# Attention pass of a two-layer GNN: order of ScalarE's copies within a batch

## The diff under test

The state scan now posts its semaphore after each half. ScalarE begins a batch by waiting for both scans of the former batch, then sets `keep_features` and the gates, turns the next queries, and only then copies the second state half of the former batch and posts `stb_set`. The first half is copied in its own batch as soon as its scan has ended. The last batch copies its second half at once.

```diff
+            def turn_states(n, k, half):
+
+                act.wait_ge(state_s, n * 2 + half + 1)
+                return nc.scalar.copy(stb[k][:, :, half * HF:(half + 1) * HF].rearrange("p b f -> p f b"),
+                                      sums_flat[:, half * HF * B:(half + 1) * HF * B].rearrange("p (f b) -> p f b", b=B))
+
             def batch_b(i, first):
                 for k in range(2):
                     n = i * 2 + k
+                    if not (first and k == 0):
+                        act.wait_ge(state_s, n * 2)
+                        settle(act)
+                    keep_features(n + 1, 1 - k)
                     gates(n + 1, 1 - k)
-                    keep_features(n + 1, 1 - k)
                     if not last_batch(n):
...
                         turn_queries(1 - k)
                         nc.scalar.copy(idx[k][:], src_all[:, bass.ds((n + 2) * B, B)]).then_inc(idx_set, 1)
+                    if not (first and k == 0):
+                        turn_states(n - 1, 1 - k, 1).then_inc(stb_set, 1)
                     act.wait_ge(dif_s, n + 1)
...
-                    act.wait_ge(state_s, n + 1)
-                    for half in range(2):
-                        done = nc.scalar.copy(stb[k][:, :, half * HF:(half + 1) * HF].rearrange("p b f -> p f b"),
-                                              sums_flat[:, half * HF * B:(half + 1) * HF * B].rearrange("p (f b) -> p f b", b=B))
-                        if half == 0 and last_batch(n):
-                            act.wait_ge(chunk_s, 4)
-                            nc.scalar.activation(weight, masked, ACT.Exp, scale=SCALE).then_inc(chunk_act, 1)
-                    done.then_inc(stb_set, 1)
+                    turn_states(n, k, 0)
+                    if last_batch(n):
+                        act.wait_ge(chunk_s, 4)
+                        nc.scalar.activation(weight, masked, ACT.Exp, scale=SCALE).then_inc(chunk_act, 1)
+                        turn_states(n, k, 1).then_inc(stb_set, 1)
...
-                if half == 1:
-                    done.then_inc(state_s, 1)
+                done.then_inc(state_s, 1)
```

## The computation

```python
e = jnp.sum(q[d_all] * k[s_all], axis=-1) / np.sqrt(HD).astype(np.float32)
m = jax.lax.stop_gradient(jax.ops.segment_max(e, d_all, num_segments=n))
p = jnp.exp(e - m[d_all])
z = jax.ops.segment_sum(p, d_all, num_segments=n)
alpha = p / z[d_all]
agg = jax.ops.segment_sum(alpha[:, :, None] * v[s_all], d_all, num_segments=n)
```

## The kernel as it stood

| what | value |
|---|---|
| median of 3 runs | 5314.37 us (5314.19 to 5321.09) |
| profiled execution, own time | 5309.9 us |
| its span | 5308.3 us |
| VectorE busy | 2853.8 us (54%) |
| ScalarE busy | 2110.1 us (40%) |
| GpSimd busy | 3536.6 us (67%) |
| L1617 on VectorE, idle before it | 205.3 us, of it 198.9 released by ScalarE L1047 |
| L1081 on ScalarE, idle before it | 801.9 us, of it 652.8 released by VectorE L1743 |
| HBM traffic over the span | 152 GB/s |

### One profiled run, no edit

One profiled execution on the slowest core, in us unless ns is written; L12 is line 12 of the kernel. 1 busy time (PEld: TensorE's weight loads), 2 busy tenths in 40 slices (PEclk: granted clock), 3 DMA queues, 4 the chain that ended last, 5 costly groups with the idle time before them and its releaser, 6 DMA issues.

```text
span 5308.3 us, 21845 instructions
## 1 busy us (share of the span) xinstructions
PE 502.0 (9%) x2377; PEld 349.3 (7%) x2377; DVE 2853.8 (54%) x4386; ACT 2110.1 (40%) x2140; POOL 3536.6 (67%) x3610
## 2 busy tenths in 40 slices
PE   4510000000000000000088000000000000000007
PEld 2300000000000000000066000000000000000004
DVE  7728888888888888888777222222222222222222
ACT  3414444444444444444367343333333333333321
POOL 4666666666666666666443677777777777777755
PEclk8755555555555555555589555555555555555557
DMA  9985555555555555555455232222222222222223
GB/s 364 376 301 175 195 191 186 195 194 194 195 192 193 179 190 192 195 192 187 134 114 112 89 106 94 94 94 94 94 94 90 90 94 94 94 95 94 94 82 118
DMA packets 235482, 816.45 MB, mean 154 GB/s; under 512 B 67005, under 2 KB 93789, under 8 KB 185242
## 3 DMA queue, kind: packets, MB, share of 16 engines
q0 software_dynamic: 143232, 344.58, 23.4%
q1 hardware_dynamic: 77464, 457.58, 22.2%
q10 hardware_dynamic: 14722, 13.70, 0.8%
HBM read 455.00 MB, written 354.21 MB: 152 GB/s over the span
## 4 chain that ended last, share of the span: by engine, by line
POOL 30%; issue 23%; DVE 15%; DVEq 9%; ACT 8%; PE 6%; DMA 4%; ACTq 3%; another core or an unknown queue 2%; SPq 1%; POOLq 0%
POOL arena L635 30%; DVE ps L1727 4%; DVE arena L1743 4%; DMA q_edges<-arena 3%; ACT ps L1047 3%; DVEq L1769 3%; DVE ps L1623 3%; ACTq L1066 2%; PE ps L1314 2%; DVEq L1710 2%; ACT arena L1042 2%; PE ps L1303 2%; ACT arena L1081 1%; DVEq L1715 1%
## 5 line engine op out<-in xcount | busy, mean ns | idle before, releaser
L635 POOL DMA_INDIRECT arena<-h_tab,idx x1568 | 1606.2, 1024 | 581.2 <-issue 561.7
L635 POOL DMA_INDIRECT arena<-kv_tab,idx x1568 | 1481.9, 945 | 736.0 <-issue 635.3
L1920 DVE SCALAR_TENSOR_TENSOR ps<-arena,keep,ps 128x128 f32<-128x128 f32 x97 | 42.4, 438 | 1671.0 <-issue 1378.3
L1185 ACT COPY ps<-arena 128x2048 f32<-128x2048 f32 x97 | 347.9, 3587 | 952.7 <-DMA arena<-h_tab,idx 952.7
L1081 ACT COPY arena<-arena 128x1024 f32<-128x1024 f32 x196 | 360.4, 1935 | 801.9 <-DVE arena L1743 652.8
L1198 ACT COPY arena<-arena 128x2048 f32<-128x2048 f32 x97 | 354.2, 3652 | 402.2 <-DVE arena L1927 232.5
L1623 DVE TENSOR_TENSOR_SCAN ps<-arena,ps 128x256 f32<-128x256 f32 (+2 forms) x584 | 502.9, 861 | 0.3
L1743 DVE TENSOR_TENSOR_SCAN arena<-arena,ps 128x1024 f32<-128x1024 f32 x196 | 445.7, 2274 | 10.3 <-issue 3.5
L1927 DVE TENSOR_TENSOR_SCAN arena<-arena,ps 128x1024 f32<-128x1024 f32 x194 | 433.1, 2274 | 7.5 <-issue 0.4
L1047 ACT COPY ps<-arena 128x1024 f32<-128x1024 f32 x196 | 361.3, 1876 | 10.1 <-DMA arena<-q_edges 4.0
L635 POOL DMA_INDIRECT arena<-states,node_idx x196 | 193.4, 987 | 149.9 <-issue 63.7
(11 more groups left out here) (249 smaller groups left out, 2477.3 us busy)
## 6 DMA issues: line engine op xcount, KB each, us to landing
states<-arena SPq DMA_DIRECT2D x98, 1152.0 KB
q_edges<-arena SPq DMA_DIRECT2D x98, 1024.0 KB
arena<-q_edges SPq DMA_DIRECT2D x98, 1024.0 KB
states<-arena SPq DMA_DIRECT2D x98, 1024.0 KB
arena<-kv_tab,idx POOLq DMA_INDIRECT x1568
arena<-h_tab,idx POOLq DMA_INDIRECT x1568
kv_tab<-arena ACTq DMA_DIRECT2D x14, 896.0 KB
arena<-kv_tab SPq DMA_DIRECT2D x14, 448.0 KB
```

What stands on the lines that cost most here:

```text
L635: pool.indirect_dma_start(to, None, tab, bass.IndirectOffsetOnAxis(ap=at, axis=0)).then_inc(done, 16)
L1185: nc.scalar.copy(rows_now, rows[k].rearrange("p b f -> p f b")).then_inc(rows_turned, 1)
```

## On the chip

About level: a run takes 0.47% more time than it did.

| | before | changed |
|---|---|---|
| median | 5320.26 us (8 runs) | 5346.61 us (8 runs, 5339.56 to 5349.78) |
| ratio | | 1.0047, 95% interval 1.0036 to 1.0058 |
| span of the profiled execution | 5308.3 us | 5335.6 us |
| attention pass, us a batch, from the first to the last of the 98 `zrun` scans (L1764, now L1771) | 22.64 | 22.89 |
| undisturbed batch | 22.13 | 19.92 |

The kernel is slower by 0.47%. Nearly the whole loss lies in the attention pass: 0.25 us on 97 steps is 24 us, of 26 us in the medians.

A forecast was written before the change was run, and what follows sets the result against it. VectorE was taken to set the attention pass's pace at 22.61 us a batch, GpSimd next; 20.5 us, 2.1 less on 97 batches, gives 204 us, so 5314 becomes about 5112 us, range 5080 to 5185.

The forecast's parts named there:

- The wait for the queries: Attention pass: VectorE's one wait, 2.16 us a batch for the turned queries, removed by starting the turn 2.3 us earlier.
- The step that failed: Attention pass: with most scattered VectorE pauses staying and GpSimd level with VectorE, a batch takes 20.5 us, 2.1 less.
- the next limit: Attention pass: GpSimd's own period of 20.1 to 20.2 us a batch, level with VectorE's 20.0 us, bounds it after the change.
- fixed tax: Attention pass: some 0.5 us a batch of scattered VectorE issue pauses, most of which was to stay.
- The way to the other side: Attention pass: later store and query load slow each other, queries come 2.5 us late, about 5350 us; slower had chance 0.03.

## Review

### Why the prediction was wrong

The change was forecast to give 204 us (5314 to 5112 us) and cost 26 us (5320.26 to 5346.61 us).

**The main cause.** A pause is here an idle stretch of VectorE for which the profile shows no releaser; an undisturbed batch is one without a pause or a wait for gathered rows. VectorE reaches the end of an undisturbed batch 2.2 us sooner, 19.92 in place of 22.13 us, and loses that, and 0.25 us more, to pauses and late rows: pauses grew from 0.48 to 2.31 us a batch, the wait of the products for gathered rows from nothing to 0.75 us. With 8 of GpSimd's 16 gathers a batch left out of the changed kernel (and VectorE's product replaced by a maximum of the same duration, so that old rows could be used again), the pauses fell to 0.03 us, the batch to 19.97 us and the kernel to 5072.35 us, where the kernel before took 5345.90 us in that series. So the gathers that GpSimd posts beside VectorE make the pauses. All ten kernels with 16 gathers a batch posted 0.68 to 0.71 of them per us over the pass, 22.6 to 23.4 us for 16, though their undisturbed batches ran from 19.9 to 22.5 us. None went below 22.58 us, and the kernel before was already there with 22.60 us. Time taken from VectorE's batch came back as pauses of VectorE. That this rate is a fixed limit is not shown: with an undisturbed batch of 22.3 us, the changed kernel with repeated work took 23.11 us and not 22.6.

**The wait for the queries was read rightly.** It was to go entirely, the turn starting about 2.3 us earlier, the state half ending just before the exponential is wanted, and VectorE alone to need 20.0 us. The trace shows no wait, the turn 2.3 us earlier relative to the products, and 19.92 us. The state half ends at 1516.17, 0.34 us after what the exponential needs (L1724, ready at 1515.83), but nothing of VectorE waits for it.

**The step that failed** is this one: the pauses of 0.5 us a batch would mostly stay as they were, and GpSimd's own 20.1 to 20.2 us a batch would be "the next limit", level with VectorE's 20.0, so 20.5 us a batch. Measured were pauses of 2.31 us, 0.75 us of waiting for rows, and 22.89 us a batch over the pass. It took 16 posts at 1.25 us as a rate that the chip holds with VectorE running beside it. That is what GpSimd's own rows say, but the trace before never ran at it for more than 30 posts in a row: GpSimd rested 2.4 us in nearly every batch. And it took the pauses as a fixed tax. With 16 gathers they go with the pace: 0.3 to 0.8 us a batch where the undisturbed batch took 22.1 to 22.5 us, 1.8 to 3.6 us where it took 19.9 to 20.6. Lengthening VectorE's batch in the changed kernel by 2.4 us of repeated work brought them from 2.31 to 0.80 us.

**The way to the other side was named wrongly.** The time that it gave, about 5350 us, is near the 5346.61 measured, but that is luck: queries landing 2.5 us late were to make it slower, and the profile page of the changed kernel has 4.2 us of waiting for them in the whole program. In an undisturbed batch the query load came 3.5 us after the store, at 1520.37, and not 9.8 us after it, at about 1526. The store 5 us later in the batch, with the load behind it, does play a part: with this alone, in the kernel before, the time was 5345.16 us, 25 us over. But with the store early again in the changed kernel (the state half copied before the query turn) the time was only level with before, 5321.89 us, though its undisturbed batch is 1.5 us shorter. The place of the store accounts for the last half per cent, not for the missing 204 us.

**What was ruled out.** Posting the store from ScalarE left 3.00 us of pauses; cutting the query loads to one partition left 3.19; gathers of 16 rows in place of 128 left 3.58. So it is neither the posting of the store by SyncE nor the bytes of load or gathers. The bytes of the store were not cut, but the kernel with 8 gathers moved the same store every 19.97 us and did not pause. 45 instructions a batch on VectorE in place of 35, in the kernel before, gave 0.29 us of pauses, so a fixed rate of about one instruction in 0.65 us is not the cause. That run had the slow pace of 22.5 us, at which the pauses are small anyway, so it does not exclude every effect on how VectorE gets its instructions; 31 a batch in the changed kernel still left 1.84.

**What stays open** is how GpSimd's posts hold VectorE. The Trainium skill, page SBUF — State Buffer, section SBUF: two separate sides, says that some forms of VectorE's instructions compete with GpSimd's for one pair of ports, under an exclusive lock that is held for a whole instruction. The pauses do not fit that alone: in a pause of 3.47 us (1561.80 to 1565.27) two gather instructions began and ended, at 1562.91 and 1564.16, at their usual distance of 1.25 us, and the next pause, of 3.06 us, went on for 1.15 us after GpSimd's last gather instruction had ended (1567.61 to 1568.76). No run took the lock away.

### What to carry to other kernels

An engine's undisturbed period, read from rows of a stretch in which it rests, need not be a rate that it can hold; divide the count by the time over many batches and look whether other variants reach more. Where VectorE shows pauses without a releaser beside a GpSimd that posts gathers nearly all the time, suspect a limit that both share, and try a run with fewer gathers before cutting the waits of the other engines. Before a reordering, check what the pauses do when the batch is made shorter or longer, with a few us of repeated work.

### What the runs showed of the hardware

**Gathers and VectorE.** With 16 gathers a batch VectorE paused 1.84 to 3.58 us a batch at an undisturbed batch of 19.9 to 20.6 us; with 8 gathers it paused 0.03 us. Gathers of 16 rows in place of 128 did not lessen the pauses (3.58 us).

**SyncE's own instructions.** SyncE is slow in a stretch of its own. Its instructions for the query load, from 1000 to 2500 us (ns min/median/max), in the kernel before and in the changed kernel:

```profile
L564 SPq FUSED_REGOPS  x66: 2/688/709, 1018.8 to 2495.9; - x66
L564 SPq FUSED_REGOPS  x65: 2/698/717, 1014.6 to 2476.6; - x65
L564 SPq MOVE arena<-q_edges x65: 1/690/709, 1015.3 to 2477.3; - x65
```

with half of the gathers:

```profile
L564 SPq FUSED_REGOPS  x66: 2/55/55, 1003.7 to 2302.2; - x66
L564 SPq MOVE arena<-q_edges x66: 9/29/29, 1003.8 to 2302.3; - x66
```

and in the changed kernel with the stores posted by ScalarE, whose VectorE paused 3.00 us a batch:

```profile
L564 SPq FUSED_REGOPS  x65: 55/55/55, 1017.5 to 2483.1; - x65
L564 SPq MOVE arena<-q_edges x65: 29/29/29, 1017.6 to 2483.2; - x65
```

These register instructions of the load take 0.69 to 0.70 us in the median (the MOVE in the kernel before 0.36) where SyncE also posts the stores and 16 gathers a batch run, and 0.03 to 0.06 us where either is missing. In the changed kernel those ahead of the store (L554) take 0.03 to 0.06 us as well. These slow instructions are no sign of VectorE's pauses: the kernel before has them at 0.48 us of pauses a batch, and the kernel with the stores on ScalarE has none in these rows at 3.00 us. A register instruction reads and writes no tensor, so a lock on SBUF's ports would not by itself explain it.

**A period.** In the kernel before, from 755 to 1542 us, the longest pauses came every seventh batch, and in the changed kernel with 2.4 us of repeated work over the whole pass; in the changed kernel it was mostly two in seven. What has that period was not found. It is not that of the loading of instructions: with the query loads cut to one partition pauses began every 69 us (577.64, 646.73, 716.04 and 785.31 us), while an instruction queue moved a packet of 8 KB every 81 to 87 us (578.47, 665.39, 746.74 and 831.41 us).
